# A four-stage transformer slice on one core: row transposes moved into the drain of the stage ahead, sums added between the next chunk's blocks, ten chunks of weights dequantised between FFN blocks

## Chip, cores and metric

One core of one Trainium2 chip. The metric is the device time of one execution in microseconds; of several executions the median is given. The trace is of one of them.

## What is computed

x holds 1024 tokens of 512 values (2 x 512 x 512). LN is a LayerNorm without gain or bias.

```python
x = x + A(LN(x))      # silu(x Wg) with the half of its values that are smallest by |.| set to 0, times x Wu, then Wd; inner width 1376
x = x + F(LN(x))      # silu(x G) * (x U), then D; inner width 1792; G, U, D from 4-bit codes
x = x + attention(LN(x))   # 32 heads of 16, then the output projection
x = x + F(LN(x))      # the same weights as the first F
# dequantisation: (code - zero) * scale, zero and scale for each group of 128 rows and each column
```

## The kernel before

Each engine (TensorE or PE, VectorE or DVE, ScalarE or ACT, GpSimd or POOL, and SyncE or SP, which starts most transfers) has its program written out by hand; semaphores order them, and every queue runs in the order in which it is written. x stays in SBUF. Matmuls are made exact enough by splitting operands into a high and a low float16 half (ACT or POOL writes the high one, DVE or POOL the low one, and `mm3` does high x high, high x low and low x high).

The tokens are cut into 8 tiles of 128 rows. Stage A takes them in pairs. F takes them in two chunks of 4 tiles (`CHUNKS` = 2, `CH` = 4), so F runs four times: F(0,0), F(0,1), F(1,0) and F(1,1), here the first to the fourth chunk. Attention lies between F(0,1) and F(1,0).

**A chunk of F** (`ffn_chunk` on each engine) goes over `FB` = 14 blocks of 128 inner columns. For a block PE computes gate and up in four groups each, one for each quantisation group of rows, since the scale differs: two matmuls a group. ACT evicts the first group (L717), DVE scales and adds the other six (L1101, L1112). ACT applies silu (L722), DVE multiplies gate and up (L1118), ACT writes the high half (L726), POOL the low half (L518), and PE multiplies with the down weights, 12 matmuls in four token tiles, two blocks later (L1329 to L1331), into the banks 0 to 3. Down waits for `hf_lo`, POOL's low half, and in F(0,x) for `q_lo`, the dequantised down weights. PE's loop has FB + 2 rounds; the last two hold only the rest of the additions' groups and the down matmuls of the blocks 12 and 13. At the end DVE adds the four sums to x (L1140).

**LayerNorm of a chunk** is done ahead of it: DVE makes statistics (L982), the inverse root by three Newton steps on tiny operands (L988 to L805) and the normalised rows (L996); these stand between the last blocks of the chunk before (n = FB - 3 to FB). Then PE turns the rows (L1419, 16 transposes), ACT copies the high half (L711), DVE subtracts for the low half (L1010), and the next chunk's matmuls wait for `ln_lo`. All of that stands behind the last down matmuls. The two chunks of the second F are one hardware loop (`Fori`), so the fourth chunk also normalises rows for a chunk that doesn't come.

**POOL** dequantises the gate and up weights in 56 chunks (L494, L497), then the down weights in 28 (`N_D`; L504, L506, L508, L512, L514, five operations on 128 x 256 each), and only then comes to the low halves of F(0,0). SP loads codes, zeros and scales of the down chunks into two buffers, each transfer waiting for POOL to have freed its part (L417 to L428). In F(0,1) POOL also scales and splits the attention weights between blocks (`attn_part`).

**Around F(0,0)**: DVE's program has the selection of stage A's last pair between its blocks (`last_pair`: mask L873, the 8 largest L877, and so on). After F(0,0) PE turns the last pair's products (L1340) and multiplies them with A's down weights (`pair_down`), DVE adds these (L1015), normalises tiles 6 and 7 one after the other, and F(0,1) starts. **After attention** DVE inverts the softmax sums of the last heads (L1299), multiplies (L1301), splits (L1314), PE projects (`project_out`) and DVE adds to x (`projected`, L1263).

## Time and profile before

| | us |
|---|---|
| median of 3 runs | 933.74 (929.04 to 934.32) |
| the profiled execution | 931.58 |
| its span in the profile | 929.8 |

| engine | busy us | share | instructions |
|---|---|---|---|
| PE | 803.6 | 86% | 4033 |
| DVE | 701.5 | 75% | 1221 |
| ACT | 429.2 | 46% | 582 |
| POOL | 427.4 | 46% | 640 |

The shares are means over stages that differ: stage A up to 191 us, F(0,0) to 318, the last pair to 347, F(0,1) to 445, attention from 451 to 723, F(1,0) from 730 to 825, F(1,1) from 830 to 924. Times in the views are us from the span's start. A row of a timeline gives start, length, engine, line, operation, tile written <- tiles read, shapes, how many are merged, and in brackets the idle time of the engine before it with what ended it. A matmul's length is that from its start to its end in a pipeline; matmuls that follow each other start sooner than the one ahead has ended.

### The profile page before, as it was taken

Reading aid. Unit: us, or ns where it says so; the run is one execution under the profiler, and the core shown is the slowest. Engines: PE = TensorE matmul, PEld = TensorE weight load, DVE = VectorE, ACT = ScalarE, POOL = GpSimd, SP = SyncE. Lnnn points to the kernel's source line nnn. Section 1 sums busy time; section 2 is a strip of 40 time slices with the busy share of each in tenths; the row PEclk is TensorE's granted clock in tenths of the full one; section 3 lists DMA queues with packets and bytes.
Section 4 is the critical chain, followed back from the end, with each engine's and each line's share of the span. In section 5 each row is a group of like instructions: output and inputs, shape, how many; then the busy total and the mean of one; then the engine's idle time right before and its main releaser. Section 6 shows DMA issues by size and latency. Waiting matters only on the chain.

```text
span 929.8 us, 12342 instructions
## 1 busy us (share of the span) xinstructions
PE 803.6 (86%) x4033; PEld 329.8 (35%) x4033; DVE 701.5 (75%) x1221; ACT 429.2 (46%) x582; POOL 427.4 (46%) x640
## 2 busy tenths in 40 slices
PE   3999999950999779997898898988898799979995
PEld 1555555520443343443343312111123244334442
DVE  6885839660998557789656699999995788868886
ACT  5778383750333214343121377776764344334341
POOL 0587869898111103864384875953811011111111
PEclk9999999985999999999999999998999899999999
DMA  9755543432000022000043002313522000010001
GB/s 362 220 147 155 149 124 96 123 111 85 1 1 0 1 106 98 1 1 1 5 89 44 23 22 47 66 33 41 52 24 23 1 1 1 1 45 0 0 0 45
DMA packets 49333, 54.48 MB, mean 59 GB/s; under 512 B 11660, under 2 KB 40316, under 8 KB 49276
## 3 DMA queue, kind: packets, MB, share of 16 engines
q1 hardware_dynamic: 41980, 47.86, 18.9%
q0 software_dynamic: 7296, 5.91, 3.9%
q8 instruction: 29, 0.48, 0.2%
q14 instruction: 28, 0.23, 0.1%
HBM read 41.02 MB, written 2.10 MB: 46 GB/s over the span
## 4 chain that ended last, share of the span: by engine, by line
PE 26%; issue 25%; POOL 22%; DVE 16%; DMA 6%; SPq 4%; ACT 2%; DVEq 0%; POOLq 0%; ACTq 0%
DVE work L1251 9%; PE ps L1474 5%; PE ps L1329 5%; POOL work L518 5%; PE ps L1330 5%; PE ps L1331 5%; PE ps L1590 3%; POOL work L494 3%; DMA work<-in_gate_w 3%; DMA work<-in_up_w 3%; POOL work L508 2%; POOL work L504 2%; POOL wf L497 2%; POOL wf L514 2%; PE ps L1563 2%
## 5 line engine op out<-in xcount | busy, mean ns | idle before, releaser
L1474 PE MATMUL ps<-work,wf 128*128 128x512 f16 x896 | 240.2, 393 | 22.5 <-DVE work L1010 9.6
L518 POOL TENSOR_TENSOR work<-work 128x512 f16<-128x512 f32 x56 | 65.0, 1160 | 316.7 <-ACT work L726 316.7
L1101 DVE SCALAR_TENSOR_TENSOR wa<-ps,work,wa 128x512 f32<-128x512 f32 x168 | 125.2, 745 | 55.8 <-PE ps L1474 50.1
L1251 DVE TENSOR_REDUCE work<-ps 128x1 f16<-128x512 f32 x256 | 159.8, 683 | 8.9 <-PE ps L1563 8.8
L767 ACT ACTIVATE wa<-ps 128x1024 f32<-128x1024 f32 x128 | 126.0, 1023 | 57.3 <-PE ps L1576 57.3
L1112 DVE SCALAR_TENSOR_TENSOR wa<-ps,work,wa 128x512 f32<-128x512 f32 x168 | 125.5, 747 | 22.5 <-PE ps L1474 16.3
L1474 PEld LDWEIGHTS ps<-work,wf 128*128 128x128 f16 x896 | 87.4, 100 | 143.1 <-issue 14.4
L717 ACT ACTIVATE wa<-ps,work 128x512 f32<-128x512 f32 x112 | 76.1, 680 | 133.7 <-PE ps L1474 133.7
L1329 PE MATMUL ps<-wa,work 128*128 128x512 f16 (+1 forms) x328 | 121.8, 371 | 4.8 <-DVE wa L851 3.6
L1329 PE MATMUL ps<-wf,work 128*128 128x512 f16 x224 | 85.6, 382 | 44.0 <-POOL work L518 43.8
L1330 PE MATMUL ps<-wa,work 128*128 128x512 f16 (+1 forms) x328 | 121.6, 371 | 0.0
L1331 PE MATMUL ps<-wa,work 128*128 128x512 f16 (+1 forms) x328 | 121.3, 370 | 0.0
L1331 PE MATMUL ps<-wf,work 128*128 128x512 f16 x224 | 85.6, 382 | 0.0
L1330 PE MATMUL ps<-wf,work 128*128 128x512 f16 x224 | 85.5, 382 | 0.0
L1563 PE MATMUL ps<-work 48*128 48x512 f16 x224 | 70.3, 392 | 10.5 <-DVE work L1251 6.1
L722 ACT ACTIVATE work<-wa 128x512 f32<-128x512 f32 x56 | 35.2, 629 | 81.9 <-DVE wa L1101 81.9
L637 ACT ACTIVATE work<-work,cur 128x1376 f16<-128x1376 f32 x48 | 68.8, 1434 | 3.9 <-DVE cur L864 3.2
L494 POOL TENSOR_TENSOR work<-work 128x256 int32<-128x256 int32 x56 | 48.4, 864 | 42.3 <-DMA work<-in_gate_w 35.0
L1576 PE MATMUL ps<-work 49*128 49x512 f16 x224 | 59.6, 389 | 1.1 <-ACT wa L767 1.1
L726 ACT ACTIVATE work<-work 128x512 f16<-128x512 f32 x56 | 35.3, 630 | 41.3 <-DVE work L1118 37.7
L1563 PEld LDWEIGHTS ps<-work 48*128 48x128 f16 x224 | 16.6, 94 | 98.0 <-DVE work L1251 90.5
L1329 PEld LDWEIGHTS ps<-wf,work 128*128 128x128 f16 x224 | 22.0, 98 | 80.0 <-POOL work L518 56.4
(141 smaller groups left out, 1175.0 us busy)
## 6 DMA issues: line engine op xcount, KB each, us to landing
work<-in_gate_z SPq DMA_DIRECT2D x28, 128.0 KB, 2.9
work<-in_gate_w SPq DMA_DIRECT2D x28, 128.0 KB, 3.0
work<-in_up_z SPq DMA_DIRECT2D x28, 128.0 KB, 3.0
work<-in_up_w SPq DMA_DIRECT2D x28, 128.0 KB, 3.1
work<-in_down_z SPq DMA_DIRECT2D x28, 128.0 KB, 3.1
work<-in_down_w SPq DMA_DIRECT2D x28, 128.0 KB, 2.2
work<-in_down_s SPq DMA_DIRECT2D x28, 128.0 KB, 2.9
work<-in_qkvw SPq DMA_DIRECT2D x1, 3072.0 KB, 9.9
```

Source lines behind the costliest of these rows:

```text
L494: pool.tensor_tensor(codes[:, b, 0, :], codes[:, b, 0, :], codes[:, b, 1, :], ALU.subtract)\
L518: pool.tensor_tensor(h_t[b][1], h_f[b], h_t[b][0], ALU.subtract).then_inc(hf_lo, 1)
L717: act.activation((gate_sum, up_sum)[k][b], ps[:, 4, :], ACT.Copy, scale=(gate_scale, up_scale)[k](0, ib)).then_inc(act_evicted, 1)
L767: act.activation(probs[kb % PB][:, t % 2, :, :], ps[:, 3 + t % 2 * 2:5 + t % 2 * 2, :], ACT.Exp, scale=HD ** -0.5).then_inc(exp_done, 1)
L1101: dve.scalar_tensor_tensor(gate_sum[n % 2], ps[:, (6, 5, 7)[g - 1], :], gate_scale(g, n), gate_sum[n % 2], ALU.mult, ALU.add).then_inc(dve ...
L1112: dve.scalar_tensor_tensor(up_sum[n % 2], ps[:, (6, 5, 7)[g - 1], :], up_scale(g, n), up_sum[n % 2], ALU.mult, ALU.add).then_inc(dve_evict ...
L1251: dve.tensor_reduce(maxima[:, p % 2, at:at + 1], ps[:, r % 3, :], AX, ALU.max).then_inc(max_done, 1)
L1329: pe.matmul(dst, st[0], mv[0], start=first, stop=False)
L1330: pe.matmul(dst, st[0], mv[1], start=False, stop=False)
L1331: return pe.matmul(dst, st[1], mv[0], start=False, stop=last)
L1474: mm = pe.matmul(ps[:, bank, :], w[:, g, ib * P:(ib + 1) * P], x_t[part][:, g, :], start=part == 0, stop=part == 1)
L1563: pe.matmul(ps[:, r % 3, :], stack_of(0, slot, 1)[rows, 0, qt * P:(qt + 1) * P], stack_of(1, slot, 1)[rows, 0, :], start=True, stop=True). ...
```

## The change

- **Dequantisation.** Of the 28 down chunks POOL does 18 ahead of F(0,0) and one after each of its blocks' slots n = 0 to 9 (`LATE` = 10).
- **Transposes in the drain.** PE's chunk loop ends at n = FB. In its last round, after the down matmuls of block 12, `drain(0)`, `drain(1)` and `drain(2)` turn what the next stage needs: the next chunk's rows (tile 0; tile 1; tiles 2 and 3), or after F(0,0) the last pair's first tile. For this the statistics, inverse root and normalising stand two blocks sooner (n = FB - 5 to FB - 2), the rows go to banks 4, 6, 5, 7 and others (`ln_bank`), and x's halves of two stages lie elsewhere (`x_late`, `xb_t`).
- **The last down block** (`last_down`) does its eight matmuls with the high half after `hf_hi`, then the four with the low half after `hf_lo`, each of these signalling its tile (`df_tile`).
- **Sums later.** DVE adds the sums of F(1,0) after the first two blocks of F(1,1), those of attention's second half after the first two blocks of F(1,0); the sums of F(0,1) stand after the subtractions for attention. PE's first down matmuls wait for them.
- **After attention** the first three tiles are normalised before the last sum, in the order 1, 2, 0, 3; PE turns all rows ahead of the last projection, and the last inversion, product and split are done in two halves.
- The second F's two chunks are written out, without the loop, and the fourth normalises nothing.

```diff
@@ DVE: one chunk
-            def ffn_chunk(f, c):
-                i = 2 * CHUNKS * f + c
-                m0 = CHUNKS * FB * f + FB * c
-                ln_low(i)
-                st = ln_steps(i + 1)
+            def ffn_chunk(f, c, earlier=lambda j: None, following=None):
 
                 def between(n):
-                    if n == FB - 3:
-                        ln_stats(st, 1 - c, range(CH))
-                    if n == FB - 2:
-                        ln_rstd(st, 0, CH)
-                    if n == FB - 1:
-                        ln_normed(1 - c, range(2))
-                    if n == FB:
-                        ln_normed(1 - c, range(2, CH))
-
-                ffn_blocks(m0, D_CHUNK * (CHUNKS * f + c), between)
-                ffn_added(f, c)
+                    if n < 2:
+                        earlier(2 * n)
+                        earlier(2 * n + 1)
+                    if following is not None:
+                        if n == FB - 5:
+                            ln_stats(sel, following, range(CH))
+                        if n == FB - 4:
+                            ln_rstd(sel, 0, CH)
+                        if n in (FB - 3, FB - 2):
+                            ln_normed(following, range(2) if n == FB - 3 else range(2, CH))
+
+                ffn_blocks(CHUNKS * FB * f + FB * c, D_CHUNK * (CHUNKS * f + c), between)
...
+            ffn_chunk(0, 1, value_ones, 0)
+            ln_low(CHUNKS, xb_t[0])
+            ffn_added(0, 1)
...
@@ DVE: after attention
+            ln_stats(sel, 0, range(CH - 1))
+            ln_rstd(sel, 0, CH - 1)
+            dve.wait_ge(end_div, HB - 1)
+            ln_normed(0, (1, 2))
             projected(0, CH - 1)
-            divide(HB - 1)
+            ln_normed(0, (0,))
             dve.wait_ge(o_added, CH)
...
+            ln_stats(sel, 0, range(CH - 1, CH))
+            ln_rstd(sel, CH - 1, CH)
+            ln_normed(0, (CH - 1,))
...
+            dve.wait_ge(sums_moved, 64)
+            invert(0)
+            invert(1)
+            context_low(0)
+            context_low(1)
+            ln_low(2 * CHUNKS, x_late)
+            ffn_chunk(1, 0, lambda j: projected(1, j), 1)
+            ln_low(2 * CHUNKS + 1, x_t)
+            ffn_chunk(1, 1, lambda j: ffn_added(1, 0, (j,)))
+            ffn_added(1, 1)
@@ POOL
-            for c in range(N_D):
+            def down_codes(c):
...
+            for c in range(N_D - LATE):
+                down_codes(c)
...
-            ffn_chunk(0, 0, lambda n: None)
+            ffn_chunk(0, 0, lambda n: down_codes(N_D - LATE + n) if n < LATE else None)
@@ ACT: after attention
+            norm(2 * CHUNKS, x_late[0], (0, 1))
+            context_high(0)
+            norm(2 * CHUNKS, x_late[0], (2,))
+            context_high(1)
+            norm(2 * CHUNKS, x_late[0], (3,))
+            ffn_chunk(1, 0)
+            norm(2 * CHUNKS + 1, x_t[0])
+            ffn_chunk(1, 1)
@@ PE: one chunk
                 def down(ib, j):
                     if j == 0:
+                        if ib == 0 and (f, c) == (1, 0):
+                            pe.wait_ge(o_added, 2 * CH)
+                        elif ib == 0 and c == 1:
+                            pe.wait_ge(df_added, CH * (CHUNKS * f + c))
                         pe.wait_ge(hf_lo, m0 + ib + 1)
...
+                def last_down(ib):
+
+                    pe.wait_ge(hf_hi, m0 + ib + 1)
...
+                    for j in range(CH):
+                        for part in range(2):
+                            pe.matmul(ps[:, j, :], h_t[ib % 2][0][:, j * P:(j + 1) * P], fd[part][:, ib, :],
+                                      start=False, stop=False)
+                    pe.wait_ge(hf_lo, m0 + ib + 1)
+                    for j in range(CH):
+                        pe.matmul(ps[:, j, :], h_t[ib % 2][1][:, j * P:(j + 1) * P], fd[0][:, ib, :],
+                                  start=False, stop=True).then_inc(df_tile, 1)
...
+                        if n == FB and k >= 2:
+                            if k == 2:
+                                pe.wait_ge(act_evicted, 2 * (m0 + FB))
+                            else:
+                                pe.wait_ge(dve_evicted, d0 + dve_turn(FB - 1, "U1") + 1)
+                            drain(k - 2)
+                pe.wait_ge(dve_evicted, d0 + D_CHUNK)
+                drain(2)
+                last_down(FB - 1)
...
             pe.wait_ge(da_added, TILES - 3)
-            ffn_chunk(0, 0)
-            pe.wait_ge(df_added, CH)
-            pair_down(PAIRS - 1, (4, 5, 6), DO, 0)
-            pe.wait_ge(da_added, TILES)
-            ffn_chunk(0, 1)
+            ffn_chunk(0, 0, last_pair_turns)
+
+            def second_rows(g):
+                if g == 0:
+                    pe.wait_ge(df_added, CH)
+                if g == GB - 1:
+                    turn_rows(1, range(2))
+                if g == GB:
+                    turn_rows(1, range(2, CH))
+
+            pair_down(PAIRS - 1, (4, 6, 5), DO, 0, "h", second_rows)
+            ffn_chunk(0, 1, next_rows(CHUNKS))
...
+            turn_rows(2 * CHUNKS)
+            for j in range(CH):
+                pe.wait_ge(end_lo, j // 2 + 1)
+                project_out(1, j, range(HB - 1, HB)).then_inc(o_full, 1)
+            ffn_chunk(1, 0, next_rows(2 * CHUNKS + 1))
+            ffn_chunk(1, 1)
```

## Rows read from the trace of the kernel before

**Rows 1.** Stretches of the first chunk: start:end, us; busy us (instructions) by engine, granted clock, DMA.

```profile
202.20:230.90 28.70, 0.00 (x0) 0.00 (x0) 3.36 (x3) 3.25 (x6) 25.95 (x42) 0.57 0.32 93
...
230.90:317.80 86.90, 82.25 (x360) 35.18 (x360) 73.07 (x129) 30.34 (x48) 15.06 (x13) 0.96 0.00 1
```

**Rows 2.** TensorE's waits from 202 to 317: waiting line <- releaser: us, times, longest.

```profile
PE ps L1329 <- POOL work L518: 31.2, 6, 28.8
```

**Rows 3.** POOL's timeline, 120 to 250: start us, us, line, operation, tiles, [idle before <- releaser].

```profile
195.79 0.73 POOL L504 TENSOR_TENSOR work<-work 128x256 int32<-128x256 int32 x1
...
199.04 0.73 POOL L504 TENSOR_TENSOR work<-work 128x256 int32<-128x256 int32 x1
...
203.45 1.63 POOL L506 TENSOR_SCALAR work<-work 128x256 f32<-128x256 int32 x1
...
229.73 1.15 POOL L518 TENSOR_TENSOR work<-work 128x512 f16<-128x512 f32 x1
```

**Rows 4.** Timelines of PE, DVE and ACT around the pause of the first chunk.

```profile
230.94 0.61 PE L1329 MATMUL ps<-wf,work 128*128 128x512 f16 x1 [28.77 <-POOL work L518]
...
202.74 2.08 DVE L873 SCALAR_TENSOR_TENSOR work<-work,cur 128x1376 f32<-128x1376 f32 x1
...
200.88 0.63 ACT L726 ACTIVATE work<-work 128x512 f16<-128x512 f32 x1 [1.20 <-DVE work L1118]
```

**Rows 5.** The mask, L873: shortest/median/longest ns, first and last start.

```profile
L873 DVE SCALAR_TENSOR_TENSOR work<-work,cur x8: 1632/1998/2172, 58.4 to 244.3; 128x1376 f32<-128x1376 f32 x8
```

**Rows 6.** Timelines of PE and DVE from the first chunk to the second.

```profile
315.01 0.39 PE L1329 MATMUL ps<-wf,work 128*128 128x512 f16 x1 [1.60 <-POOL work L518]
...
323.71 0.63 PE L1329 MATMUL ps<-wa,work 128*128 128x512 f16 x1
...
340.38 0.69 DVE L1015 SCALAR_TENSOR_TENSOR x<-ps,x 128x512 f32<-128x512 f32 x1 [2.44 <-PE ps L1331]
...
344.97 0.66 PE L1419 MATMUL ps<-ident,work 128*128 128x128 f32 x4 [2.31 <-DVE work L996]
...
347.37 2.85 PE L1474 MATMUL ps<-work,wf 128*128 128x512 f16 x6 [1.74 <-DVE work L1010]
```

**Rows 7.** Timeline of PE from the second chunk to attention.

```profile
442.60 0.39 PE L1329 MATMUL ps<-wf,work 128*128 128x512 f16 x1 [2.66 <-POOL work L518]
...
445.20 1.91 PE L1419 MATMUL ps<-ident,work 128*128 128x128 f32 x16
...
450.77 0.39 PE L1329 MATMUL ps<-work,wa 128*128 128x512 f16 x1 [3.66 <-DVE work L1010]
...
452.49 0.63 PE L1330 MATMUL ps<-work,wa 128*128 128x512 f16 x1
```

**Rows 8.** Timelines of DVE and PE from attention to the third chunk.

```profile
714.57 3.35 DVE L1299 RECIPROCAL work<-work 128x512 f32<-128x512 f32 x1 [3.38 <-DMA work<-work]
...
720.17 0.39 PE L1329 MATMUL ps<-wa 128*128 128x512 f16 x1 [2.00 <-DVE wa L1314]
...
729.92 7.22 PE L1474 MATMUL ps<-work,wf 128*128 128x512 f16 x20 [4.47 <-DVE work L1010]
```

**Rows 9.** Timelines of PE and DVE from the third chunk to the fourth.

```profile
822.12 0.39 PE L1329 MATMUL ps<-wf,work 128*128 128x512 f16 x1 [2.04 <-POOL work L518]
...
829.98 1.04 PE L1474 MATMUL ps<-work,wf 128*128 128x512 f16 x4 [3.35 <-DVE work L1010]
...
836.92 0.75 DVE L1101 SCALAR_TENSOR_TENSOR wa<-ps,work,wa 128x512 f32<-128x512 f32 x1 [0.53 <-ACT wa L717]
...
841.09 0.39 PE L1329 MATMUL ps<-wf,work 128*128 128x512 f16 x1 [0.63 <-POOL work L518]
```

**Rows 10.** Timelines of POOL and DVE at the end of the fourth chunk.

```profile
899.81 1.16 POOL L518 TENSOR_TENSOR work<-work 128x512 f16<-128x512 f32 x1 [4.88 <-ACT work L726]
...
907.47 1.16 POOL L518 TENSOR_TENSOR work<-work 128x512 f16<-128x512 f32 x1 [6.50 <-ACT work L726]
...
924.57 2.48 DVE L1140 SCALAR_TENSOR_TENSOR x<-ps,x 128x512 f32 x4 [3.99 <-PE ps L1331]
```

More of the change, by code:

```diff
@@ L79, in hybrid_layers @@
     N_D = FB * (H // CW)
+    LATE = FB - 4
     HD1 = HD + 1
@@ L609, in _ @@
                 pool.dma_start(spread[1][HB - 1][row:row + HD, :], head_sums(ALL_PAIRS - 1, c)).then_inc(sums_moved, 16)
-            with pool.Fori(0, CHUNKS) as c:
+            for c in range(CHUNKS):
                 ffn_chunk(1, c, lambda n: None)
@@ L706, in _, with norm @@
                     count(n, 4)
-            def norm(i, high=x_t[0]):
-                for j in range(CH):
-                    act.wait_ge(ln_full, CH * i + j + 1)
+            def norm(i, high, places=range(CH)):
+                for k in places:
+                    j = ln_tiles(i)[k]
+                    act.wait_ge(ln_full, CH * i + k + 1)
                     act.activation(high[:, :, j * P:(j + 1) * P],
@@ L1203, in _ @@
             ln_normed(1, range(2, 3))
+            ln_low(1, x_t, range(2))
             down_added(TILES - 1, 0)
@@ L1333, in _, with fill @@
             fills = [0]
-            def fill(blocks, bank=TR):
-                if fills[0] >= 1 and bank == TR:
-                    pe.wait_ge(tr_lo, fills[0])
+            def fill(blocks, bank):
                 for i, blk in enumerate(blocks):
@@ L1345, in normed @@
                 pe.wait_ge(xa_norm, t + 1)
-                fill([xn_a[:, hb * P:(hb + 1) * P] for hb in range(HB)])
+                if t >= 1:
+                    pe.wait_ge(tr_lo, fills[0])
+                fill([xn_a[:, hb * P:(hb + 1) * P] for hb in range(HB)], TR)
             def project(w, bank, t, between=lambda hb: None):
@@ L1376, in part @@
                         mm.then_inc(da_full, 1)
-                if not turned:
-                    pe.wait_ge(pruned, 2 * n + 1)
-                    for g in range(GB):
-                        turn(n, 0, g, banks[g])
-                elif turned == "x":
-                    f0 -= 1
                 f1 = fills[0]
@@ L1392, in pair_down @@
                     pe.wait_ge(tr_lo, f1 + g + 1)
-                    if rows is not None and g == GB - 1:
-                        rows((0, 1))
+                    rows(g)
                     part(g, out1)
-                if rows is not None:
-                    rows((2, 3))
+                rows(GB)
             pe.wait_ge(const_ready, 1)
@@ L1413, in _, with turn_rows @@
             pe.transpose(ps[:, DO, 0:P], scale_rows, ident[:, :]).then_inc(rows_turned, 1)
-            def turn_rows(i, tiles=range(CH)):
-                for j in tiles:
-                    pe.wait_ge(ln_norm, CH * i + j + 1)
+            def turn_rows(i, places=range(CH)):
+                for k in places:
+                    j = ln_tiles(i)[k]
+                    pe.wait_ge(ln_norm, CH * i + k + 1)
                     for hb in range(HB):
@@ L1509, in ffn_chunk @@
                 d0 = D_CHUNK * (CHUNKS * f + c)
-                for n in range(FB + 2):
+                for n in range(FB + 1):
                     for k, (early, late) in enumerate(((0, "U2"), ("G1", "U3"), (1, "G2"), ("U1", "G3"))):
@@ L1538, in qkv_unit @@
                     pe.wait_ge(qkv_out, u)
-                bank = ps[:, 7 if b and n >= 8 else 3 * b + n % 4, :]
+                bank = ps[:, 4 + n % 4 if b == 0 else 7 if n >= 8 else 3 + n % 4, :]
                 for hb in range(HB):
```

172 lines of the change are left out of this document (88 added, 84 removed).

## The prediction

> **What bounds the kernel now.** I read the table of stretches first, then the waits of TensorE (PE), then the timelines of all engines around every place where PE stood still. The kernel runs in stages, and in the four FFN chunks PE is the bound: a block of one chunk issues 28 matmuls (16 for gate and up, 12 for down), 12 of them take 2.60 us (442.60 to 445.20 [rows 7]), so a block should take 6.05 us, and POOL's low half comes every 4.88 + 1.16 = 6.04 us in the undisturbed part [rows 10]. What can be won lies where PE has nothing to do. The largest such place is in the first chunk: from 202.2 to 230.9 PE does nothing at all [rows 1], and one wait of 28.8 us for POOL L518 is nearly all that PE waits in this chunk [rows 2]. The rest are the joints: between one chunk's last down matmuls and the next stage's first ones PE waits for the low half, then turns the normalised rows, then waits for DVE's L1010 [rows 6 to 9].
>
> **The late dequantisation (a).** L518, the low half of block 0, is queued on POOL behind all 28 down chunks. One chunk takes 3.25 us (195.79 to 199.04) and the last ends at 229.7, when L518 starts [rows 3]. Its input was ready long before: ACT wrote the high half at 200.88 to 201.51 [rows 4]. With ten chunks moved behind it, chunk 17 is the last one ahead; it ends at 195.8. POOL then does chunk 18 (in block 0's slot) to 199.1, waits for the high half, does L518 from 201.6 to 202.75, and then chunk 19. The first down matmul goes from 230.94 to about 202.9: 28.0 us. Two corrections. DVE's mask (L873) stands at 202.74 for 2.08 us [rows 4], it had no one behind it before, and one addition of 0.75 us follows it; the third matmul group needs that bank, so it starts at 205.6 instead of 203.9, 1.7 us lost. Against that, PE came back cold before: 0.61 us a matmul [rows 4], granted clock 0.57 in the idle stretch [rows 1], against 0.38 and a start every 0.22 us at full clock (2.60 / 12 [rows 7]). The first seven matmuls started 0.43 apart, 7 x 0.21 = 1.5 us, and after a wait of only some 1.3 us they will not. 28.0 - 1.7 + 1.5 = 27.8, of which I take **27.6**; from below 25 (POOL or DVE delays a few blocks), from above 29.5 (the whole wait and the cold start). What covers the ten chunks from now on is POOL's own idle time: L518 (1.16) and a chunk (3.25) are 4.4 us of a block of 6.05 to 6.5. Without that cover each would cost its excess, not its length. The transfers stay on SP, each asked for when the chunk two before has freed its buffer, now at least a block earlier instead of half a chunk, and nothing stands behind them on SP until the second FFN chunk's weights, 100 us later. Down block 9 needs chunk 19, block 13 chunk 27; these are done in blocks 1 and 9.
>
> One thing speaks against it, and it can be seen. The mask takes 1.63 us at its shortest and 2.17 at its longest [rows 5], and POOL's L506 takes 1.63 instead of 0.41 just while that mask runs [rows 3]. So some pairs of instructions of POOL and DVE take turns. In ten blocks more POOL reads SBUF next to DVE. By the Trainium skill, SBUF — State Buffer, section "Who interferes with whom", a DVE instruction with two SBUF inputs and a GpSimd instruction that reads SBUF exclude each other for their whole length; the trace agrees in these rows. By that rule only the mask and the gate-up product (L1118) are hit, as the additions read one operand from PSUM. The price by rows: the product waits out one POOL operation, at most 0.73 us, in up to ten blocks.
>
> **First chunk to second (b).** Before, the last down group waits 1.60 us for POOL, then runs from 315.01; DVE adds the sums; the last pair's own matmuls begin at 323.71 and are cold again [rows 6]. Now its 11 transposes (0.12 us each, as 16 take 1.91 [rows 7]) stand in the wait: from 313.4, 1.3 us. The last down block (2.6 us) follows with its high half first, which needs only ACT. The pair's matmuls start at 317.3, 6.4 us sooner. ACT and DVE empty the three banks meanwhile, and DVE's four sums (2.5 us) are done by 320, while the bank that they free is needed 8 us later. The pair ran 16.5 us (to 340.2, just ahead of DVE's sum at 340.38); without the cold start 15.4, with eight row transposes put into it 16.35: it ends at 333.65. Then the chain of tile 7 is untouched: sum, statistics, inverse root, normalise, 340.38 to 344.97 [rows 6], 4.6 us. The last step shrinks a little: before, four DVE subtractions (2.4 us to 347.37); now only tile 7's turn, ACT copy and subtraction, 2.0. The second chunk starts at 340.3 instead of 347.37: **7.0**. Bounds: 5 (pair start limited by the emptied banks) and 8.
>
> **Second chunk to attention (c).** Before: the wait of 2.66, 12 matmuls, 16 transposes of 1.91, a wait of 3.66, QKV from 450.77, again cold, 0.63 us a matmul [rows 7]. Now the transposes fill the wait from 439.9, the last block follows to 444.4, and ACT and DVE finish x's halves beside it. QKV starts at 444.4 in banks 4 to 7, while DVE adds banks 0 to 3. That is 6.4; the eight cold matmuls give back 1.7 more on PE. DVE's sums now lie between its subtractions and its first eviction, which ends up some 0.3 later than PE allows. I take **7.8**, with bounds 6 and 8.5. All behind it (stacking, maxima) starts from these evictions, and moves with them.
>
> **Attention to third chunk (d).** Before, DVE inverts the last sums at 714.57, PE does the last projection at 720.17, turns rows, and starts the chunk at 729.92 [rows 8]. Now DVE first normalises all four tiles (an extra inverse root after tile 3's statistics, 2.5 us of the chain of 4.6 in [rows 6]): it comes to the inversion at about 715.6, 1 us late. Two halves (half of the 3.35 of [rows 8], and half of a multiplication of 0.7) of 2.05 us each end at 719.8; the low halves at about 721.6, since ACT's copies stand in a row with the row copies. PE turns the rows at 718.0 to 720.0, in the former wait, and projects to 723.3. DVE's four subtractions end at 724.1, and the chunk starts there: 5.8 sooner. But four sums of 0.62 us (2.48 for four [rows 10]) that DVE did before the chunk are now in its first two blocks. In a chunk's start DVE has 0.53 us of idle time ahead of block 1's first addition [rows 9], so the first two sums cost 0.7 and the second two 1.25 of it in full, as the first down matmul waits for all four. This costs 1.9. Net **3.9**, bounds 2 and 6.
>
> **Third chunk to fourth (e).** Before: last down group from 822.12 after 2.04 of waiting, transposes, a wait of 3.35, start at 829.98 [rows 9]. Now from 820.0: 1.9 of transposes, 2.6 of down matmuls, start at 824.5: 5.5 gained. The same two pairs of sums push the first down group (841.09 [rows 9]) back by 1.9: net **3.6**, bounds 2 and 5.5.
>
> **The end (f).** The fourth chunk normalised rows that nobody uses: its statistics and its inverse root lengthen two blocks, as POOL's idle time before L518 shows: 6.50 against 4.88, twice (1.6 each) [rows 10]. Both go: 3.3. The normalising in the last block delays the last product by 0.9; the high half first takes 1.2 of POOL off the path; the sums start at the first tile, 0.6 before the last matmul. Together the last sum, which began its group at 924.57 [rows 10], moves by 2.5 beyond the 3.3: **5.8**, bounds 4.5 and 6.5. In the other chunks the statistics only stand earlier, at no change: PE has no slack there either.
>
> **The sum.** 27.6 + 7.0 + 7.8 + 3.9 + 3.6 + 5.8 = 55.7. The profiled execution took 931.58, so 875.9. It lies 0.2% under the median of the runs (933.74; 929.04 to 934.32), so I say **877** for the median. All low bounds together give 44.5, so 887; all high ones 64, so 868; both ends ask for six bounds at once.
>
> **The rivals.**
> First: POOL becomes late in the first chunk. If the product waits 0.73 in ten blocks, 7.3 us come back: 884. For it: L506's 1.63. Against it: POOL's burst of 4.4 us ends just before the next product begins (a block of 6.05 less 1.45 for product and high half is 4.6 after L518's start), so that only a stretched burst meets it.
> Second: the joints give nothing. DVE's sums between the blocks, ACT's order of copies and banks that are not yet free replace the waits that go. Then only (a) and (f) remain: 33.4, 898. For it: each joint today waits for DVE last. Against it: the row chains and the last down block use different engines, and only 1.9 us of DVE work moves into each start.
> Third, on the other side: TensorE's clock. Without its pauses PE could be held at the lower of its two levels, 1.2 GHz, for the first chunk. It has 82.25 us of busy time there [rows 1], and at half the clock starts are 0.43 instead of 0.22 apart: 82 us more, 958. It decides from about 56 us of such work on. Against it: everywhere in this trace the clock fell after PE had stood still, never in steady work, and the change takes standing away.
>
> **How the numbers follow.** Forecast 0.72, first rival 0.10, second 0.13, third 0.03, something unnamed 0.02. The range 868 to 890 holds the forecast with its bounds and the first rival. A measurement of this kernel tells about 1% from no change. Faster by over 1%: 0.95; within 1%: 0.02; slower: 0.03.
>
> **What would show it.** (a) PE's wait for L518 in the first chunk falls from 28.8 to under 2 us, and POOL's L504 to L514 alternate with L518. (b) The second chunk's first group comes some 34.6 us earlier than 347.37. (c) QKV starts 42.4 earlier than 450.77, without 0.63 us matmuls. (d, e) From the chunk's first group to its first down group it takes 13 us instead of 11.1. (f) The last four blocks are all 6.05 apart. Wrong it would be if POOL's idle time in the first chunk vanished, or if a new wait for DVE's sums (L1140, L1263) exceeded 3 us at each start.

## The result and the profile after

| | us |
|---|---|
| median of 4 runs after | 876.08 (875.24 to 877.64) |
| median of 4 runs before, same chip | 931.77 (929.04 to 934.32) |
| ratio, 95% interval | 0.940 (0.937 to 0.943) |
| the profiled execution after | 875.93, its span 874.0 |

Predicted were 877 for the median and 875.9 for the profiled execution. Faster by 6%, and the total was met; but two steps of the sum were off by over 2 us, in opposite directions, and two smaller things put at nothing were not: the clock behind a wait cost 1.6, the earlier statistics won 1.2. The page of the kernel after gives the busy times:

```profile
span 874.0 us, 11724 instructions
...
PE 795.0 (91%) x4033; PEld 327.6 (37%) x4033; DVE 701.0 (80%) x1212; ACT 425.0 (49%) x580; POOL 431.3 (49%) x640
```

The engines do nearly the same work (DVE 0.5 us less, POOL 3.9 us more, ACT 4.2 less); 55.8 us of span went. PE is busy 8.6 us less with the same 4033 matmuls; that fits with fewer of them at the lower clock.

To see where, I took marks that both traces have and subtracted (line numbers of the kernel after are higher: L518 is L530, L1010 is L1028, L1118 is L1137, L873 is L896, L1474 is L1509, L1329 is L1373, L1140 is L1159, L1263 is L1287, L1419 is L1456).

| mark | before | after | earlier by | gained since the mark above | predicted |
|---|---|---|---|---|---|
| first chunk's first group | 191.23 | 190.44 | 0.8 | 0.8 | 0 |
| first chunk's first down matmul | 230.94 | 202.04 | 28.9 | 28.1 | 28.0 |
| its last low half | 313.80 | 288.61 | 25.2 | -3.7 | -0.4 (a) |
| second chunk's first group | 347.37 | 315.02 | 32.3 | 7.2 | 7.0 (b) |
| first eviction of QKV | 454.87 | 414.71 | 40.2 | 7.8 | 7.8 (c) |
| attention's last inversion but one | 696.99 | 656.24 | 40.8 | 0.6 | 0 |
| steady blocks of the third chunk | | | 46.9 | 6.1 | 3.9 (d) |
| steady blocks of the fourth | | | 51.2 | 4.3 | 3.6 (e) |
| the last sums (L1159) | 924.57 | 867.89 | 56.7 | 5.5 | 5.8 (f) |
| the span's end | 929.8 | 874.0 | 55.8 | -0.9 | 0 |

How far such differences can be trusted is shown by a stretch that nearly all experiments leave alone. From the second chunk's last low half to the mark in attention it is 246.3 to 249.8 us in the nine profiles of the kernel after and of its variants that leave this stretch alone (248.0 in the one above). So 0.6 in attention is no more than that spread, and a span or a median alone says little about an effect of 1 to 3 us.

**First chunk.** The table of stretches of the kernel after, for the stretch that was empty on PE before, then PE's waits and POOL's and DVE's timelines:

```profile
202.20:230.90 28.70, 27.26 (x123) 11.37 (x122) 28.04 (x42) 12.59 (x20) 20.43 (x28) 1.00 0.24 57
```

```profile
PE ps L1509 <- DVE wa L1131: 3.8, 3, 2.6
PE ps L1373 <- POOL work L530: 3.1, 9, 0.6
```

```profile
200.83 1.16 POOL L530 TENSOR_TENSOR work<-work 128x512 f16<-128x512 f32 x1 [2.51 <-ACT work L739]
201.94 0.72 POOL L513 TENSOR_TENSOR work<-work 128x256 int32<-128x256 int32 x1
202.75 1.63 POOL L515 TENSOR_SCALAR work<-work 128x256 f32<-128x256 int32 x1
...
228.60 0.73 POOL L513 TENSOR_TENSOR work<-work 128x256 int32<-128x256 int32 x1
```

```profile
228.64 0.71 DVE L953 TENSOR_SCALAR above<-signs 128x2 f32<-128x2 f32 x1
...
242.91 2.14 DVE L989 SCALAR_TENSOR_TENSOR work<-work,thresh 128x1376 f32<-128x1376 f32 x1
```

PE is busy 27.26 of the 28.70 us in which it did nothing [rows 1], and its longest wait for the low half fell from 28.8 [rows 2] to 0.6. The new cost can be seen in the last two fences: DVE's 128x2 operation, started 0.04 us after POOL's L513, ends with it (0.71 us), and the prune L989 takes 2.14. In the trace before, where POOL had nothing to do in these blocks, they took:

```profile
257.10 0.16 DVE L930 TENSOR_SCALAR above<-signs 128x2 f32<-128x2 f32 x1
...
269.96 1.64 DVE L966 SCALAR_TENSOR_TENSOR work<-work,thresh 128x1376 f32<-128x1376 f32 x1
```

**Joints.** PE's timeline from the first chunk to the pair, from the second chunk to QKV, and from the third chunk into the fourth:

```profile
288.49 0.93 PE L1382 MATMUL ps<-ident,work 128*128 128x128 f32 x7
289.25 1.89 PE L1547 MATMUL ps<-wf,work 128*128 128x512 f16 x8
290.98 1.03 PE L1551 MATMUL ps<-wf,work 128*128 128x512 f16 x4
291.84 0.38 PE L1373 MATMUL ps<-wa,work 128*128 128x512 f16 x1
...
407.95 1.47 PE L1456 MATMUL ps<-ident,work 128*128 128x128 f32 x12
409.26 1.89 PE L1547 MATMUL ps<-wf,work 128*128 128x512 f16 x8
410.99 1.03 PE L1551 MATMUL ps<-wf,work 128*128 128x512 f16 x4
411.85 0.38 PE L1373 MATMUL ps<-work,wa 128*128 128x512 f16 x1
...
776.62 1.03 PE L1509 MATMUL ps<-work,wf 128*128 128x512 f16 x4
778.00 3.81 PE L1509 MATMUL ps<-work,wf 128*128 128x512 f16 x16 [0.35 <-ACT wa L730]
...
788.34 0.61 PE L1373 MATMUL ps<-wf,work 128*128 128x512 f16 x1 [1.91 <-DVE x L1159]
```

Turns, high half, low half and the next stage's first matmul stand back to back; the waits of [rows 6, 7, 9] are gone, and 0.38 stands where the cold 0.63 us matmuls were. The last row is the predicted wait for the postponed sums, 1.91 us; the third chunk has the same one (694.76, [1.91 <-DVE x L1287]). What was not predicted is the matmul's length in that row, 0.61. The table of stretches there, with the granted clock in the column behind the engines:

```profile
783.00:788.00 5.00, 2.89 (x11) 0.65 (x10) 4.89 (x8) 2.19 (x4) 1.16 (x1) 1.00 0.20 76
788.00:792.00 4.00, 3.66 (x10) 1.34 (x11) 2.14 (x4) 0.33 (x1) 0.00 (x0) 0.57 0.35 131
```

The clock is granted in full to 788 and at 0.57 behind the wait.

**The block pitch**, the time from one low half (L530) to the next, was read from POOL's timeline for every chunk; the experiments are read mainly by it. In us, for the 13 pitches of a chunk:

```text
chunk 1 before  6.60 6.78 6.45 6.39 6.38 6.48 6.32 6.32 8.73 6.58 6.05 6.04 4.95   sum 84.07
chunk 1 after   6.94 6.38 6.95 6.38 7.80 6.48 6.90 6.90 9.42 6.59 6.04 6.04 4.96   sum 87.78
chunk 2 before  5.89 6.54 6.46 6.46 6.46 5.46 6.04 6.05 6.03 6.05 7.50 8.73 5.83   sum 83.50
chunk 2 after   5.54 6.44 6.53 6.45 6.45 5.46 6.05 6.04 7.50 8.73 6.28 6.29 4.95   sum 82.71
chunk 3 before  5.54 6.04 (x8: 6.04 to 6.05)   6.04 7.66 7.73 5.21                 sum 80.53
chunk 3 after   6.73 6.04 (x6)   6.05 7.49 7.57 5.68 5.83 4.95                     sum 80.56
chunk 4 before  5.55 6.04 (x8)   6.05 7.66 7.73 5.21                               sum 80.54
chunk 4 after   8.24 6.21 6.04 (x10: 6.04 to 6.05)   4.95                          sum 79.83
```

### The profile page after: what moved, and what is told of

It reads as the page before. It is cut to its first block, busy times and chain, and to the rows that moved or that the text cites. A ratio compares the mean times of both kernels' runs of the same rounds, so it can differ in the third digit from the quotient of the medians.

```text
span 874.0 us, 11724 instructions
## 1 busy us (share of the span) xinstructions
PE 795.0 (91%) x4033; PEld 327.6 (37%) x4033; DVE 701.0 (80%) x1212; ACT 425.0 (49%) x580; POOL 431.3 (49%) x640
## 4 chain that ended last, share of the span: by engine, by line
PE 53%; DVE 28%; issue 8%; ACT 6%; POOL 3%; DMA 0%; DVEq 0%; ACTq 0%
PE ps L1509 14%; PE ps L1373 11%; DVE work L1275 10%; PE ps L1374 10%; PE ps L1375 10%; PE ps L1662 3%; ACT work L649 3%; DVE wa L1120 2%; DVE wa L1131 2%; PE ps L1635 2%; DVE wa L874 1%; PE ps L1382 1%; POOL wa L551 1%; PE ps L1456 1%; POOL work L530 1%
## 5 line engine op out<-in xcount | busy, mean ns | idle before, releaser
L1509 PE MATMUL ps<-work,wf 128*128 128x512 f16 x896 | 237.7, 387 | 16.6 <-DVE wa L1131 6.6
L530 POOL TENSOR_TENSOR work<-work 128x512 f16<-128x512 f32 x56 | 64.8, 1157 | 267.1 <-ACT work L739 267.1
L1509 PEld LDWEIGHTS ps<-work,wf 128*128 128x128 f16 x896 | 85.6, 99 | 136.1 <-DVE wa L1131 16.1
L1373 PE MATMUL ps<-wa,work 128*128 128x512 f16 (+1 forms) x328 | 121.5, 370 | 4.8 <-DVE wa L874 3.6
L1373 PE MATMUL ps<-wf,work 128*128 128x512 f16 x208 | 79.9, 384 | 10.4 <-POOL work L530 5.8
L1374 PE MATMUL ps<-wf,work 128*128 128x512 f16 x208 | 79.4, 382 | 0.0
L1375 PE MATMUL ps<-wf,work 128*128 128x512 f16 x208 | 79.3, 381 | 0.0
L1373 PEld LDWEIGHTS ps<-wa,work 128*128 128x128 f16 x328 | 32.4, 99 | 41.1 <-issue 6.9
```

Source lines behind the costliest of these rows:

```text
L530: pool.tensor_tensor(h_t[b][1], h_f[b], h_t[b][0], ALU.subtract).then_inc(hf_lo, 1)
L1373: pe.matmul(dst, st[0], mv[0], start=first, stop=False)
L1374: pe.matmul(dst, st[0], mv[1], start=False, stop=False)
L1375: return pe.matmul(dst, st[1], mv[0], start=False, stop=last)
L1509: mm = pe.matmul(ps[:, bank, :], w[:, g, ib * P:(ib + 1) * P], x_in[part][:, g, :], start=part == 0, stop=part == 1)
```

## The experiments

My theory after reading the two traces: the parts add up; the first chunk's 3.7 us come from pairs of POOL and DVE instructions that take turns; the two starts of the second F pay for DVE's four sums and for a clock that falls behind the wait. The rivals stand with each run.

**One part undone, and one alone.** In the kernel after:

```diff
-    LATE = FB - 4
+    LATE = 0
```

> The changed kernel with all 28 down chunks ahead of the first FFN chunk again (LATE = 0), everything else as changed. Theory (step a is worth what its own stretch lost, 24.4 us between the two traces: last low half of the first chunk 25.2 us sooner less 0.8 that stage A was shorter): 876 + 24.4 = 900.5, one wait of PE of 28 to 29 us for the low half of block 0, and blocks of the first chunk 3.7 us shorter in sum than in the changed kernel. Rival (the parts lean on each other, the joints only gain because POOL is early): more than 903 or less than 897.

Measured: 899.91 (898.35 to 906.29), ratio 0.969 (0.964 to 0.974), span 897.1. The first chunk's pitches sum to 83.81, 4.0 less than in the kernel after and close to the 84.07 of before. Two of them differ from those of before and cancel: the first is 7.48 for 6.60, where the low clock behind the long wait lasts longer (0.71 granted in 234 to 236, 1.00 there before), and the tenth 5.66 for 6.58. In the kernel before, the loop over down chunks split alone:

```diff
+    LATE = FB - 4
-            for c in range(N_D):
+            def down_codes(c):
...
+            for c in range(N_D - LATE):
+                down_codes(c)
-            ffn_chunk(0, 0, lambda n: None)
+            ffn_chunk(0, 0, lambda n: down_codes(N_D - LATE + n) if n < LATE else None)
```

> The kernel before with only the ten down chunks moved between the blocks of the first FFN chunk. Theory: 931.8 - 24.4 = 907.4; PE's wait for block 0's low half under 1 us; the blocks 1 to 9 of the first chunk take the same 6.9, 6.4, 7.0, 6.4, 7.8, 6.5, 6.9, 6.9, 9.4 us as in the changed kernel. Rival (part a is worth its whole wait, and what the changed kernel lost in these blocks comes from another part of it): 903.5, with blocks as in the kernel before.

Measured: 905.40 (904.78 to 907.85), 0.972 (0.969 to 0.976). Its first chunk has the pitches of the kernel after (sum 87.69, first low half at 200.09). So the rest without the dequantisation gains 931.8 - 899.9 = 31.9, the dequantisation alone 26.4; together 58.3 where both in one gain 55.7. They are nearly additive: the 2.6 between the two sums is within the spread of attention above. The pitches are plainer, and by them the loss of 3.7 belongs to the dequantisation alone.

**What costs the 3.7 us.** POOL's late chunks on one column in place of 256; the halves are filled by a memset. Ten of the 28 down chunks are zero, so this leaves out part of the computation:

```diff
+                late = c >= N_D - LATE
+                w = 1 if late else CW
-                value_i, value, product = quant_i[:, b, 0, :], quant[:, b, 0, :], quant[:, b, 2, :]
+                value_i, value, product = quant_i[:, b, 0, 0:w], quant[:, b, 0, 0:w], quant[:, b, 2, 0:w]
...
+                if late:
+                    pool.memset(hi, 0.0).then_inc(q_hi, 1)
...
+                    pool.memset(lo, 0.0).then_inc(q_lo, 1)
```

> The changed kernel, in which the ten late chunks do almost nothing: their first three POOL operations work on one column of 256, and the two that write the halves are memsets (so ten of 28 chunks of the down weights are zero; the order, waits and transfers stay). Theory (POOL's and DVE's instructions that both read SBUF in the same time exclude each other): the mask and prune instructions of DVE fall from 2.14 to 1.64 us, the small ones of the selection from 0.4 to 0.7 to 0.16 to 0.23, and the nine block lengths of the first chunk come back to those of before: 3.7 us less, 872.3. Rival (the lost 3.7 us come from DVE's backlog, since the pause no longer lets it catch up, or from the waits of POOL's chunk on its transfers): no change, 876.

Measured: 873.93 (872.98 to 875.70), 0.939 (0.936 to 0.943), span 871.2. The chunk's pitches are 6.92 6.39 6.44 6.39 6.39 6.48 6.32 6.32 8.73 5.67 5.83 6.05 4.95, sum 82.88: 4.9 less than after. The first nine make up 3.8 of it. All that stood out there is back at its length of before: the third pitch of 6.95 is 6.44, the 7.80 is 6.39, both 6.90 are 6.32, 9.42 is 8.73. So POOL's work on the late chunks is the cause of the 3.7, and DVE's backlog and the waits for transfers, which stayed, are not. The other 1.1 lie in the tenth and eleventh pitch (5.67 and 5.83 for 6.59 and 6.04) and are a matter of TensorE's clock. The two us ahead of the tenth low half in the table of stretches, in the kernel after and then in this one:

```profile
262.98:264.98 2.00, 2.00 (x6) 0.76 (x5) 1.86 (x4) 0.63 (x1) 0.00 (x0) 0.50 0.01 4
```

```profile
259.50:261.50 2.00, 2.00 (x11) 0.89 (x10) 1.89 (x4) 0.63 (x1) 0.02 (x1) 1.00 0.01 4
```

In this block, that of the inverse root, PE has little to do for some 4 us (0.55 and 0.80 busy in 258.98 to 260.98 and 260.98 to 262.98), and the granted clock fell behind that in the kernels before and after, but not here. Only 2.8 of the 4.9 reach the span, above all since the third chunk's first pitch is 8.17 here (6.73 in the kernel after): the clock again, below.

**Can they be avoided by placing?** POOL waits, ahead of each late chunk, for DVE's last addition of the block:

```diff
-            ffn_chunk(0, 0, lambda n: down_codes(N_D - LATE + n) if n < LATE else None)
+            def late_codes(n):
+                if n < LATE:
+                    pool.wait_ge(dve_evicted, dve_turn(n + 1, "U2") + 1)
+                    down_codes(N_D - LATE + n)
+            ffn_chunk(0, 0, late_codes)
```

> The changed kernel with one wait more: POOL starts its late chunk only after DVE's first up sum of the next block (U2), that is after the selection's instructions of this block, so that it runs beside DVE's additions out of PSUM. Theory (mutual exclusion with instructions of two SBUF inputs): DVE's selection runs at its full speed, some 3 us come back; the chunk then ends up to 0.6 us after the next high half, which costs PE little, as it waits for DVE in these blocks: 873 to 874.5. Rival one (any POOL work beside DVE costs the same): 876. Rival two (the low half is now late in every block, 0.6 x 9): 879 to 881.

Measured: 877.26 (874.94 to 878.43), 0.942 (0.938 to 0.945): no gain. Three rows of lines from 200 to 262 of this kernel (shortest, median and longest in ns), and PE's wait in its first chunk:

```profile
L901 DVE SCALAR_TENSOR_TENSOR work<-work,cur x2: 1677/1677/1677, 202.8 to 216.7; 128x1376 f32<-128x1376 f32 x2
...
L994 DVE SCALAR_TENSOR_TENSOR work<-work,thresh x2: 1676/1676/1677, 244.7 to 251.6; 128x1376 f32<-128x1376 f32 x2
...
L1142 DVE SCALAR_TENSOR_TENSOR work<-wa,work x9: 785/1226/1231, 199.9 to 255.4; 128x512 f32<-128x512 f32 x9
```

```profile
PE ps L1378 <- POOL work L530: 7.4, 10, 0.9
```

The same lines in the kernel after:

```profile
L896 DVE SCALAR_TENSOR_TENSOR work<-work,cur x2: 2140/2140/2141, 202.0 to 215.3; 128x1376 f32<-128x1376 f32 x2
...
L989 DVE SCALAR_TENSOR_TENSOR work<-work,thresh x2: 2127/2136/2144, 242.9 to 249.8; 128x1376 f32<-128x1376 f32 x2
...
L1137 DVE SCALAR_TENSOR_TENSOR work<-wa,work x9: 691/693/777, 199.4 to 254.0; 128x512 f32<-128x512 f32 x9
```

Mask and prune are freed (1.68 for 2.14), and the gate-up product, which was free, now waits: 1.23 for 0.69 in nearly every block. And PE waits 7.4 us for low halves in place of 3.1. By the pitches, the first nine sum to 64.95 for 64.15, so the delay costs 0.8; the tenth and eleventh are 1.1 shorter, but there the clock stayed at 1.00, as in the run with one column. (The median also holds a third chunk with a first pitch of 8.07.) Here the general delay only moved the turns from the selection to the product, on which the low half depends. This is the first rival of the prediction in kind (product waits, POOL late), at 0.54 a block.

**The sums at the start of the fourth chunk** (first edit) **and of the third** (second edit), each in the kernel after:

```diff
-            ffn_chunk(1, 1, lambda j: ffn_added(1, 0, (j,)))
+            ffn_added(1, 0)
+            ffn_chunk(1, 1)
```

> The changed kernel with the sums of the third chunk added ahead of the fourth chunk's blocks (behind its subtractions), as the change does it for the second chunk, instead of after its first two blocks. Theory: DVE stands idle for 2.2 us at this chunk's start anyhow, so four sums of 2.5 us delay its first addition by 0.4; the wait of 1.9 us of PE for DVE's last sum goes, and with it the fall of the clock behind it (0.61 us matmuls at 788.3, 1.6 us). So the second block of the fourth chunk takes 5.6 instead of 8.2 us, and the first low half comes as late as before or up to 0.6 sooner: 3 us less, 873. Rival (the sums are cheapest between blocks, they delay the chunk's start in full): 876 to 878, and the clock stays a matter of the start, not of this wait.

```diff
-            ffn_chunk(1, 0, lambda j: projected(1, j), 1)
+            for j in range(CH):
+                projected(1, j)
+            ffn_chunk(1, 0, following=1)
```

> The same for the third chunk: attention's last sums ahead of its blocks. Here DVE's idle time is 1.5 us, so the start is delayed by 1.0; PE's wait for the last sum (1.9 us) goes. Theory: 1 to 1.9 us less, 874.5, and no clock fall in the second block of the third chunk (it fell in two of the earlier runs, 8.1 instead of 6.7 us, and not in the other two). Rival: no change, 876.

Measured: 874.33 (873.59 to 876.22), 0.939 (0.936 to 0.942), and 874.95 (872.19 to 875.94), 0.938 (0.935 to 0.941). The medians differ from that of the kernel after by no more than the width of the runs; the pitches are plain. Fourth chunk with its sums ahead: 5.54 6.03 6.05..., sum 76.96 for 79.83, 2.9 less. Third with its sums ahead: 5.53 6.05..., sum 79.36 for 80.56, 1.2 less (this start had kept its clock in the kernel after). Ahead of the chunk the four sums, 2.48 us together, cost next to nothing. From the third chunk's last low half to the fourth's first it is 12.95 us (13.01 in the kernel after), and from the mark in attention to the third's first low half 36.2 (36.0). DVE is idle there, waiting for ACT's first eviction (2.17 us at 778.04 in the kernel after). Placed after the first and the second block they stand where DVE has no slack. In the second of these runs the fourth chunk, which it does not edit, kept its clock (first pitch 6.74, sum 78.16); 1.7 us of its total come from that and not from the edit.

**The transposes behind the last down block again**, in the first three chunks; the rest of the change stays:

```diff
-                        if n == FB and k >= 2:
-                            ...
-                            drain(k - 2)
-                pe.wait_ge(dve_evicted, d0 + D_CHUNK)
-                drain(2)
                 last_down(FB - 1)
+                pe.wait_ge(act_evicted, 2 * (m0 + FB))
+                pe.wait_ge(dve_evicted, d0 + D_CHUNK)
+                for k in range(3):
+                    drain(k)
```

> The changed kernel with the drain's transposes behind the last down block again in the first three chunks; all else as changed. Theory (the transposes fill PE's wait, and ACT's and DVE's halves run beside the last down block): the last down block starts when the high half is there, 1.2 us sooner, then 16 transposes (1.9 us) and the halves (2.6 us) stand alone: 3.5 us more at each of the two joints after the second and the third chunk, 1 to 1.5 us more after the first, where ACT and DVE have three banks to empty first; pauses of 3 us may also cost up to 1.6 us of low clock each: 884 to 888. Rival (the joint is bound by DVE's sums and chain, transposes are hidden anyway): under 879.

Measured: 881.71 (881.24 to 882.33), 0.947 (0.944 to 0.949), span 879.6: between the two expectations. From the third chunk's last low half to the fourth's first it is 15.64 us (13.01 in the kernel after), from the first chunk's to the second's 38.13 (36.90), and from the second chunk's last to QKV's first eviction 9.3 (6.5). PE's timeline at the third joint:

```profile
777.47 1.90 PE L1547 MATMUL ps<-wf,work 128*128 128x512 f16 x8 [0.37 <-ACT work L739]
779.21 1.03 PE L1551 MATMUL ps<-wf,work 128*128 128x512 f16 x4
780.07 1.91 PE L1456 MATMUL ps<-ident,work 128*128 128x128 f32 x16
783.88 1.04 PE L1509 MATMUL ps<-work,wf 128*128 128x512 f16 x4 [1.90 <-DVE work L1028]
```

The transposes' 1.91 us are on the path again, and behind them 1.90 of waiting for DVE's L1028; but the high half first (L1547) still fills the wait for POOL. Of the 5.3 us won at this joint, about half (2.6) is the place of the transposes.

**Statistics in the fourth chunk again**, as in the third:

```diff
-            ffn_chunk(1, 1, lambda j: ffn_added(1, 0, (j,)))
+            ffn_chunk(1, 1, lambda j: ffn_added(1, 0, (j,)), 0)
```

> The changed kernel whose fourth chunk again makes the statistics, inverse root and normalised rows that nobody reads. Theory: blocks 9 and 10 of the fourth chunk take 7.5 us instead of 6.05, blocks 11 and 12 get 0.6 us of it back as in the third chunk: 2.4 us more, 878.4. By my prediction, which took the statistics' place as without effect: 3.3 us more, 879.3. Rival (the work lies in DVE's idle time and only the shape of the tail counted): 876.

Measured: 879.22 (878.73 to 881.40), 0.944 (0.941 to 0.947), the fourth chunk's pitches 82.24 in sum for 79.83: 2.4, as expected. POOL's timeline shows the two blocks that the statistics lengthen and what follows:

```profile
839.72 1.16 POOL L530 TENSOR_TENSOR work<-work 128x512 f16<-128x512 f32 x1 [4.88 <-ACT work L739]
847.22 1.16 POOL L530 TENSOR_TENSOR work<-work 128x512 f16<-128x512 f32 x1 [6.34 <-ACT work L739]
854.79 1.16 POOL L530 TENSOR_TENSOR work<-work 128x512 f16<-128x512 f32 x1 [6.41 <-ACT work L739]
860.46 1.16 POOL L530 TENSOR_TENSOR work<-work 128x512 f16<-128x512 f32 x1 [4.51 <-ACT work L739]
866.29 1.16 POOL L530 TENSOR_TENSOR work<-work 128x512 f16<-128x512 f32 x1 [4.68 <-ACT work L739]
```

The blocks behind are 5.67 and 5.83 us, shorter than the steady 6.05: with the statistics two blocks sooner, the late low halves are partly caught up before the chunk ends.

**Everything together.** Both starts with their sums ahead, and POOL's late chunk held back only in the slots 5 and 9, which hold the small operations:

```diff
+            def late_codes(n):
+                if n in (5, 9):
+                    pool.wait_ge(dve_evicted, dve_turn(n + 1, "U2") + 1)
+                if n < LATE:
+                    down_codes(N_D - LATE + n)
```

> The changed kernel with three edits: the sums of the third and of the fourth chunk's start ahead of the blocks (both experiments above), and POOL's late chunks of blocks 5 and 9 started only after DVE's first up sum of the next block, the two in which starting later paid (7.0 instead of 7.8 us, and 9.26 + 5.46 instead of 9.42 + 6.59). Theory (the three don't touch each other): 2 + 3 + 1.5 less than the changed kernel on the same chip, 869.5. Rival (what is saved at a start is lost to the clock, which falls somewhere else): within 2 us of the changed kernel.

The unedited kernel after ran beside it on one chip, five executions each:

> The changed kernel itself, beside e7 on one chip: 876, and again 8.2 us for the second block of the fourth chunk.

Measured: 872.31 (871.65 to 872.62), 0.936 (0.934 to 0.939), against 878.20 (875.72 to 879.29), 0.942 (0.939 to 0.945), for the kernel after on the same chip. 5.9 us better than the change, and the best of all. Its third and fourth chunks sum to 79.35 and 76.97, its first to 86.19 (87.78), less than hoped. The selection's block fell from 7.80 to 7.14, but the inverse root's stayed at 9.51 and the next was 5.81; the 9.26 and 5.46 hoped for had come with the full clock, and here it fell in this block again (0.52 granted in 261.2 to 263.2). Of what the third start won against the unedited kernel (79.35 for 82.03), 1.5 is the clock, which fell there in that profile. At the fourth start:

```profile
775.92 1.03 PE L1518 MATMUL ps<-work,wf 128*128 128x512 f16 x4
...
786.40 0.38 PE L1382 MATMUL ps<-wf,work 128*128 128x512 f16 x1 [0.72 <-POOL work L530]
```

```profile
775.48 2.48 DVE L1165 SCALAR_TENSOR_TENSOR x<-ps,x 128x512 f32<-128x512 f32 x4 [0.30 <-PE ps L1560]
```

The sums follow the last down matmul, PE waits 0.72 us for POOL instead of 1.91 for DVE, and the matmul is 0.38 long: full clock. From first group to first down matmul it is 10.48 us, 11.72 in the kernel after.

## Why the prediction was right or wrong

**What bounds it, and (a).** Right on the wait, and on its end: the first down matmul came 28.1 us sooner for 28.0, and POOL did the ten chunks in its own idle time. The step that failed is the size of what the two engines' turns cost. Its two corrections for the first block (-1.7 for the mask, +1.5 for the cold start) came out together about as said: the first pitch is 6.94 for 6.60, -0.3 for -0.2, though the third matmul group did not wait for its bank (the longest wait there is 0.38 us, for ACT at 204.75). But DVE lost 3.4 us more in the pitches two to nine: 1.4 at the selection, twice 0.6 at the prune, 0.7 at the inverse root, 0.1 in all at the others. The sum was 24.4 for 27.6, below the bound of 25. The wrong sentence is "only the mask and the gate-up product (L1118) are hit": it left out the prune, which has two SBUF inputs as well, and the small operations of the selection and of the inverse root, among them several TENSOR_SCALAR. The Trainium skill, SBUF — State Buffer, "Who interferes with whom", names both kinds: instructions with two SBUF inputs, and copies and tensor_scalar in a two-port mode. The trace agrees for the first kind: L989, with two SBUF inputs, goes from 1.64 to 2.14. L953, a TENSOR_SCALAR, goes from 0.16 to 0.71; that it ran in such a mode no run shows. A list of every DVE instruction in the ten blocks with its inputs would have had them in it.

**The first rival** (the product waits 0.73 in ten blocks) did not occur, as the reason given would have it: 0.691 was the shortest and 0.777 the longest in nine, and POOL's first two bursts end at 206.44 and 212.16, where the products start at 206.34 and 212.72. The fourth experiment shows how near it lay: a POOL that starts its burst later brings it about.

**(b)** held: 7.2 for 7.0. **(c)** came to 7.8 for 7.8, but in part by luck: from the last low half (441.36 before, 408.22 after) to the first eviction the joint gave 7.0. Of this 5.8 is QKV's earlier start (6.4 predicted) and 1.2 what the cold matmuls gave back (1.4 predicted, DVE's delay taken off). The other 0.8 is the second chunk's own pitches, 82.71 for 83.50, for which the prediction had nothing. The mark "34.6 earlier" for the second chunk was off (32.3) by (a)'s error alone, since 27.6 + 7.0 stands behind it. What the place of the transposes is worth is shown by the run with them behind the last block again: 1.2, 2.8 and 2.6 at the three joints. That they fill the wait for the low half, and that the high half first takes the rest of it, rests on the timelines; the high half first wasn't undone by itself.

**(d)** was too low: 6.1 for 3.9. The start came 6.1 sooner (5.8 predicted), and the 1.91 us of waiting for the sums was there. But "From the chunk's first group to its first down group it takes 13 us instead of 11.1" is wrong: 11.74 after, and 11.65 before. Two things were missed. The row for the first stood in [rows 8]: 20 matmuls in 7.22 us, a cold start as in (a), which I counted there and in (c) and forgot here. PE's idle time ahead of the start fell from 4.47 to 0.42, these matmuls run at full clock, and the last two additions' matmuls ahead of the first down stand 1.2 sooner (9.23 for 10.41 behind the start). The second: of the 1.91 us of waiting, 0.6 to 0.7 would have been spent on POOL's low half anyway (0.63 at the same place in [rows 9], 0.72 in the kernel with everything together), so the sums cost 1.2, as the run with the third chunk's sums ahead measured, and not 1.9. The 1.2 of the warm start, these 0.7 and the start's 0.3 are the 2.2.

**(e)** came to 4.3 for 3.6, from four terms of which one was predicted well: the joint 5.3 (5.5 predicted). Start to first down grew by 0.6 and not by 1.9: again 1.2 for the sums, of which a cold start that went (16 matmuls took 5.09 us before, 3.81 after) gave back 0.6. The clock behind the wait cost 1.6 more, predicted as nothing. And "the statistics only stand earlier, at no change" was wrong by 1.2 us: the third chunk's last five pitches are 31.5 us and were 32.7.

**(f)** 5.5 for 5.8. Putting the statistics and rows back costs 2.4, and the place two blocks sooner is worth 1.2 here too (the pitches three to thirteen sum to 67.8 us in that run and to 69.0 before). Together that is 3.6 for a predicted 3.3 + 0.9. The last block (from the last low half to the sums 2.2 us for 4.2: high half first, sums from the first tile) gave 1.9 for 1.2 + 0.6. The prediction's own terms, 0.9, 1.2 and 0.6, add up to 2.7 and were taken as 2.5. The pitches ahead of the last are 6.04, as said. Behind the last sum the span needs 3.6 us where it needed 2.75. This 0.9 is in every run that has the whole change or most of it (3.6 to 3.7), and not in the one with the dequantisation alone (2.7); its cause is open.

**The second and third rival.** "The joints give nothing" fell with the marks. The clock's rival fell too: PE is held at 1.00 through 202 to 231. But its direction was not empty: the clock did fall, not in steady work but behind a wait of 1.9 us in a stretch of PE that has other gaps.

So the total came within 1 us of the prediction by luck, because errors met: -3.2 in (a), -0.3 in (f) and -0.9 behind the last sum against +2.2 in (d), +0.7 in (e), +0.2 in (b), +0.8 ahead of the first chunk and +0.6 in attention. The last two were not predicted and not tried, and 0.6 is within attention's spread.

## What to carry to other kernels

When work is moved beside another engine's, list every instruction of the other that runs in those blocks, the small ones too, with what it reads, and take the price of an overlap from a row where such a pair already met; a delay that frees one instruction can put the next, more urgent one into its place. Where a wait is taken away, look at the matmuls behind it: the cold start that goes with it was worth 0.6 and 1.2 us at the two starts here, half or all of what the postponed sums cost. Work that is put off to shorten a joint is only free where its engine is idle: the same four sums cost 1.2 us inside two blocks, 2.9 with a fall of the clock behind the wait for them, and 0.2 at most ahead of them. And where the clock can fall or stay in the same code, compare the parts of a trace, not only its total.

## What the runs showed of the hardware

A DVE operation on 2 elements a partition took as long as the POOL instruction that it met: 0.71 us instead of 0.16, when it started 0.04 us after POOL's L513 of 0.73. Which of a pair pays depends on who starts first: the mask holds POOL's L515 to 1.63 us (0.41 in a block without a mask or prune), and POOL holds DVE's mask and prune from 1.64 to 2.14.

Behind a wait of 1.9 us in PE near a chunk's start the granted clock fell (0.57 in the stretch 788 to 792) in 11 of the 16 such starts in all profiles taken, and stayed at full in five; where it fell, the first pitch was 8.0 to 8.3 us, where it stayed, 6.7. In all eight starts without that wait (two of the kernel before, two with the dequantisation alone, four with the sums ahead) it did not fall there. What decides between the 11 and the five was not found, and it makes two profiles of the same kernel differ by 1.5 us: the kernel after had its third chunk at 80.56 in one and 82.03 in the other.

In the first chunk's block with the inverse root, where PE idles in pieces, it was similar: the clock fell to between 0.50 and 0.59 in nine of the twelve profiles, the kernel before among them, and stayed at 1.00 in three (the kernel after with all 28 chunks ahead again, with POOL on one column, and with POOL held back in every late slot), whose tenth and eleventh pitch together are 11.5 us in place of 12.6 in the kernels before and after.
